# Loading the entries of the late expert blocks through Sync, by a row number held in a register

### Which function is being tuned?

```python
x = layernorm(x + mamba(x))                 # (2, 2048, 256)
# the experts
router_probs = softmax(x @ Wr)
expert_idx = argmax(router_probs)           # one of 8 for each token
p_max = max(router_probs)
def expert_mlp(w1, b1, w2, b2):             # 256 -> 1024 -> 256
    h = gelu(x @ w1 + b1)
    return h @ w2 + b2
out = p_max * (output of the token's own expert)
x = layernorm(x + out)
```

### Which lines change?

The indirect gathers of the entries of blocks 8 to 38 leave GpSimd's loop. In their place Sync, after its last expert load and once the table is complete, reads for each late block the first row number out of `idx_i` into a register and issues a plain transfer of the 128 rows from there. All 31 count on one semaphore, and GpSimd waits once for all 31 ahead of the row gather of block 8.

```diff
-        g_entry = [sem(f"entries_gathered{n}") for n in range(2)]
+        g_entry = sem("late_entries_loaded")
@@ sync, after the last expert loads
             expert_dma(sp, s_late[5], 5, (1,))
             expert_dma(sp, s_late[6], 6)
             expert_dma(sp, s_late[7], 7)
+            sp.wait_ge(s_route, 1)
+            for c in range(STATIC, BLOCKS):
+                slot = sp.value_load(idx_i[0:1, c - STATIC:c - STATIC + 1], min_val=0, max_val=SLOTS - P)
+                sp.dma_start(entries[:, c, :], slots[bass.ds(slot, P), :]).then_inc(g_entry, 16)
@@ gpsimd
             def bstep(i):
-                c = i + AHEAD + 1
-                if STATIC <= c < BLOCKS:
-
-                    wait(pool, s_route, 1)
-                    pool.indirect_dma_start(entries[:, c, :], None, slots,
-                                            bass.IndirectOffsetOnAxis(ap=idx_i[:, c - STATIC:c - STATIC + 1], axis=0),
-                                            bounds_check=SLOTS - 1, oob_is_err=False).then_inc(g_entry[c % 2], 16)
                 c = i + AHEAD
                 if 0 <= c < BLOCKS:
 
-                    if c >= STATIC:
-                        wait(pool, g_entry[c % 2], 16 * ((c - STATIC) // 2 + 1))
+                    if c == STATIC:
+                        pool.wait_ge(g_entry, 16 * (BLOCKS - STATIC))
                     wait(pool, g_r, 4 * (c - ROWS) + 2)
                     pool.indirect_dma_start(xg[c % ROWS], None, x1_rows[:, :], entry(c),
                                             bounds_check=limit_in, oob_is_err=False).then_inc(g_x[c % ROWS], 16)
```

### What does the profiler show before the change?

How to read it: one execution, slowest core, us unless ns; L and a number is a source line. 1 busy time by engine, 2 the same in 40 slices (tenths; PEclk the granted TensorE clock), 3 DMA queues, 4 the chain that set the end, 5 groups by cost and what they waited for, 6 DMA issues and landing times. The chain is left out here.

```text
span 755.4 us, 15002 instructions
## 1 busy us (share of the span) xinstructions
PE 690.7 (91%) x4956; PEld 568.6 (75%) x4956; DVE 519.2 (69%) x1492; ACT 450.3 (60%) x1092; POOL 459.7 (61%) x470
## 2 busy tenths in 40 slices
PE   6678999999999999999998619999999999999992
PEld 4565777777777777677775418999999999999991
DVE  2768999999999999999997551444444444444432
ACT  2558888989889898888997413333433334333330
POOL 1046676677877777767887442556666666666431
PEclk9889999999999999999999957999999999999997
DMA  8980000000003101021002108211011110111100
GB/s 270 342 287 1 1 1 2 30 23 22 29 15 112 55 19 29 23 77 30 21 18 55 24 15 275 79 39 43 29 41 30 37 43 29 43 32 35 36 1 1
DMA packets 33869, 43.27 MB, mean 57 GB/s; under 512 B 7709, under 2 KB 28961, under 8 KB 33666
## 3 DMA queue, kind: packets, MB, share of 16 engines
q1 hardware_dynamic: 28034, 32.92, 13.3%
q0 software_dynamic: 5760, 9.38, 4.4%
HBM read 33.60 MB, written 9.60 MB: 57 GB/s over the span
## 5 line engine op out<-in xcount | busy, mean ns | idle before, releaser
L1177 DVE SCALAR_TENSOR_TENSOR arena<-bank,arena 128x128 f32<-128x128 f32 x576 | 155.7, 342 | 11.6 <-ACT arena L904 11.6
L839 PE MATMUL bank<-arena 128*128 128x128 f32 x1248 | 148.2, 277 | 0.0
L839 PEld LDWEIGHTS bank<-arena 128*128 128x128 f32 x1248 | 145.1, 195 | 0.1
L518 POOL TENSOR_TENSOR one_pass<-arena 128x1024 fp32r<-128x1024 f32 x64 | 120.1, 1896 | 38.7 <-ACT arena L889 38.7
L851 PE MATMUL bank<-arena 128*128 (+1 forms) x624 | 141.0, 379 | 0.0
L1009 ACT ACTIVATE arena<-bank,arena 128x128 f32<-128x128 f32 x312 | 89.3, 370 | 84.5 <-PE bank L839 84.5
L851 PEld LDWEIGHTS bank<-arena 128*128 128x128 f32 x624 | 115.6, 190 | 14.1
L639 PEld LDWEIGHTS bank<-arena 128*128 128x128 f32 x768 | 94.5, 196 | 17.0 <-issue 14.2
L639 PE MATMUL bank<-arena 128*128 128x131 f32 x768 | 96.2, 282 | 5.6 <-DVE arena L1177 5.6
L1330 DVE TENSOR_TENSOR arena<-bank,arena 128x256 f32<-128x256 f32 x39 | 16.6, 425 | 100.8 <-PE bank L851 100.8
L508 POOL TENSOR_TENSOR arena<-arena 128x512 f32<-128x512 f32 x32 | 33.4, 1043 | 77.3 <-ACT arena L941 77.3
(11 more groups left out here) (164 smaller groups left out, 1208.7 us busy)
## 6 DMA issues: line engine op xcount, KB each, us to landing
arena<-in_L_ffn_W SPq DMA_DIRECT2D x16, 1024.0 KB, 9.8
arena<-in_L_attn_u SPq DMA_DIRECT2D x16, 256.0 KB, 5.3
arena<-in_L_attn_u SPq DMA_DIRECT2D x32, 128.0 KB, 2.1
x_rows<-arena SPq DMA_DIRECT2D x32, 128.0 KB, 1.7
arena<-in_L_attn_in_proj_w SPq DMA_DIRECT2D x1, 1280.0 KB, 9.5
arena<-in_L_ffn_b SPq DMA_DIRECT2D x1, 1024.0 KB, 10.4
arena<-x_rows,arena POOLq DMA_INDIRECT x39, 2.9
out<-arena POOLq DMA_INDIRECT x39, 2.5
```

Source lines behind the costliest of these rows:

```text
L518: pool.tensor_tensor(ub[part], heads(values_, c, P), masks[:, M_LE, :].unsqueeze(1) .broadcast_to([P, NH, P]), ALU.mult).then_inc(q_ub, 1)
L839: mm = pe.matmul(bank[(1, 6)[p] + m // 4][:, (m % 4) * P:(m % 4 + 1) * P], w1_cur[p][:, k, m * P:(m + 1) * P], xgT[p][:, k, :], start=(k = ...
L1177: dve.scalar_tensor_tensor(out=cv[p][:, m, :], in0=conv_in(m, k, P), scalar=cw_sb[:, m, k:k + 1], in1=cv[p][:, m, :], op0=ALU.mult, op1=AL ...
```

### How long did it take before?

| what | value |
| --- | --- |
| time, median of three | 757.38 us |
| profiled execution: time, span | 757.28 us, 755.4 us |
| granted TensorE clock, mean | 0.964 |
| TensorE busy, whole span | 690.7 us (91%) |
| GpSimd busy, whole span | 459.7 us (61%) |
| TensorE busy from 480 to 700 us | all of the 220 us |
| entry gathers on GpSimd (L565), 31 | 52.4 us busy, 1.69 us each |
| the first block's first product (L839), after 14.6 us of idle time | 6.24 us for 32 matmuls |
| the same of the second and all later blocks | 3.74 us for 32 matmuls |
| the two steps of the power on GpSimd (L587, L589) | 0.23 and 0.57 us |
| the normalisation on VectorE (L1341) | 0.41 us |
| table of the late blocks complete (VectorE) | 448.3 us |

### Faster or slower?

New time over old: 1.0201, so slower.

The changed kernel takes 772.53 us (median of six runs, 769.76 to 774.6) against 757.24 us for the kernel before (six runs, 753.59 to 759.02): a ratio of 1.0201, 95% interval 1.0174 to 1.0228, slower by about 15 us. The interval has 2% in it and lies well clear of no change.

A forecast was written before the change was run, and what follows sets the result against it. TensorE sets the pace in the expert stage, but GpSimd's wait for all 31 loads would idle it ahead of block 6: 757.4 + 19.1 (idle) + 2.5 (slower first product) = 779 us, range 764 to 795.

The forecast's parts named there:

- buys almost nothing: Expert stage: GpSimd's entry gathers, about 52 us busy, run beside TensorE's back-to-back products, so removing them gains almost nothing.
- The predicted chain: GpSimd's release to block 6's first product: two DMA issues 2.9 us, power and normalisation 1.3, copy 1.2, together about 5.6.
- the time until all loads have landed: Sync's loop after the last expert load: 31 blocks at 1.45 us end at 509.3, last landing 3 us later, 512.3.
- Cold clock after the gap: Block 6's first product on TensorE after idling: 2.5 us added, from an earlier product taking 6.24 us instead of 3.74.
- The strongest way to the other side: Sync overlaps register loads with issues, under 0.85 us a block; entries there by 493, time stays 757.3 us; same: chance 0.08.

### Why was the prediction right on the course of events and too high on the size?

The prediction was 779 us, with a range of 764 to 795, for 757.4 before: 21.6 us lost. Measured were 15.3 us (772.53 - 757.24).

**The main cause.** In the changed kernel Sync loads the entries of 31 blocks one after another, at 1.10 us for the usual one and 1.22 on average, and GpSimd waits for all 31 ahead of a power that VectorE needs before it copies w1 of block 6 for TensorE. GpSimd was held until 506.98, 18.35 us, and TensorE stood idle for 11.47 us and ran the next product 2.4 us slower. With GpSimd waiting at that place for only the first 8 loads, for the other 23 eight blocks later, and all else as in the changed kernel, the time was 757.25 us, that of the kernel before within 0.2%. The wait for all is what costs, not the loads.

**GpSimd's gathers were worth nothing where they stood.** It was predicted that taking them off buys almost nothing, since TensorE had no idle gap after the second block. This held: with the gathers gone and the wait short, the ratio to the kernel before was 1.0009 (0.9998 to 1.0020).

**Where the wait bites.** The predicted chain, from GpSimd's wait through row gather, scatter, power, normalisation and copy to block 6's first product, appeared step by step. From GpSimd's release to that product "about 5.6" us were predicted, though the three terms given for it (2.9, 1.3 and 1.2) add up to 5.4; the rows give 512.17 - 506.98 = 5.2.

**The term that was mis-sized is the time until all loads have landed.** The prediction had 1.45 us a block, 31 blocks and 3 us of landing, 47.9 us after the last expert load was issued. Measured from the same point (465.30 + 1.57 = 466.87) to GpSimd's release it was 40.1 us: 38.0 until the last issue ended, 1.22 us a block, then 2.1. So 7.0 of the 7.8 us too many lie in the step. It had been put together from a plain issue (0.5 us), a register load (about 0.8 from load to assertion, read from TensorE's), its check, and address arithmetic. The 0.8 was misread: in the rows of TensorE's register load in the kernel before, the first starts of load and assertion, 509.6 and 510.4, give 0.8, but the longest of the 31 loads took 481 ns against a median of 301, and the last starts, 726.8 and 727.4, give 0.6. The rows have no other check than the assertion, which takes 18 ns, so nothing was to be added for one. On Sync, in the changed kernel, load to assertion was 0.7 us the first time (466.9 to 467.6) and 0.5 the last (503.8 to 504.3), with about 0.2 for the address (504.3 to 504.5) and 0.34 for the issue. One more register load in each step, tried by itself, lengthened the loop by 16.1 us over 30 steps, 0.54 us each. So the idle gap was 11.5 us where 19.1 were predicted.

The page "DMA: Bandwidth & Descriptors" of the Trainium skill, section "Latency and other measured facts", puts the floor of such a register load at about 600 ns. The trace differs: Sync's additional load cost 0.54 us here, a little below that floor, and the measurement decides.

**Cold clock after the gap.** The prediction added 2.5 us for the product behind the gap, from the first product of the stage, which took 6.24 us after an idle stretch of 14.6. The row shows 6.12 us in place of 3.74, so 2.4. That the two agree so well is partly luck: behind 14.2 to 14.7 us of idle time, that first product of the stage took between 5.47 and 6.42 us in the traces of the six kernels. The granted clock in these stretches of the changed kernel (the columns are the stretch, its length, busy time of TensorE, its weight loads, VectorE, ScalarE and GpSimd, then clock, DMA share and GB/s; an x stands before a number of instructions):

```profile
480.00:500.00 20.00, 20.00 (x138) 18.72 (x137) 6.68 (x16) 7.62 (x26) 4.14 (x6) 1.00 0.11 15
500.00:512.00 12.00, 0.70 (x5) 0.37 (x3) 1.57 (x4) 0.37 (x1) 4.41 (x5) 0.64 0.11 22
512.00:516.00 4.00, 3.83 (x18) 3.86 (x19) 2.89 (x7) 0.00 (x0) 3.17 (x5) 0.50 0.20 66
516.00:530.00 14.00, 14.00 (x93) 13.08 (x93) 4.56 (x11) 5.33 (x18) 4.96 (x6) 0.96 0.12 40
```

The clock was full before the gap, fell in it, and stood at 0.50, the 1.2 GHz level, for the first four microseconds of work after it. From 530 to 700 us it was 1.00 again.

The page "TensorE: Matmul & The Clock Gate" of the Trainium skill, section "Part 1: The HAM clock gate", states that there are just these two rates, half and full; the values 0.64 and 0.96 above are then means of stretches with both. By that rule, the trace agrees: the stretch of 512 to 516 stands at exactly 0.50, and that of 480 to 500 at 1.00.

**The sum.** Gap and clock make 11.5 + 2.4 = 13.9 us of the measured 15.3 (772.53 - 757.24). The profiled span grew by 15.9 us. The prediction has nothing for the other 2.0, which brought its number nearer by chance. They had arisen by the second block, whose first product began 1.8 us later (first the line of the kernel before, then that of the changed one):

```profile
462.52 3.74 PE L839 MATMUL bank<-arena 128*128 128x128 f32 x32
```

```profile
464.30 3.74 PE L836 MATMUL bank<-arena 128*128 128x128 f32 x32
```

Long before, in the Mamba stage, the granted clock was lower in the first 60 us and in the next 60. The first two lines are of the kernel before, the last two of the changed one:

```profile
0.00:60.00 60.00, 41.37 (x275) 33.38 (x276) 31.44 (x103) 28.95 (x63) 12.78 (x22) 0.89 0.84 283
60.00:120.00 60.00, 56.41 (x428) 41.04 (x426) 56.50 (x161) 49.89 (x99) 37.76 (x31) 1.00 0.01 2
```

```profile
0.00:60.00 60.00, 41.50 (x263) 33.03 (x263) 30.85 (x100) 26.55 (x56) 11.36 (x21) 0.85 0.84 283
60.00:120.00 60.00, 57.34 (x431) 42.02 (x430) 54.72 (x155) 50.11 (x102) 37.29 (x31) 0.97 0.01 2
```

The change edits nothing that runs there. The kernel in which GpSimd waited for 24 loads showed the same (0.86 and 0.97); those with 8 loads in the first group, with fixed row numbers and with two register loads showed 0.89 and 1.00, like the kernel before. That the lower clock cost the 2 us is not shown. Two of the changed kernel's six runs had a span of 768.0 us at a mean clock of 0.957 and 0.958, where the profiled one had 771.3 at 0.950, so the loss may be one that comes and goes between runs of the same kernel. Whether it does, or has to do with the kernels, was not tried, and stays open. It concerns about 2 us and not the main cause.

**The strongest way to the other side** that the prediction named was a Sync loop with under 0.85 us a block, with the time unchanged. It was right as a condition: with row numbers fixed in the program, and so no register load, a step took 0.67 us on average and the time was 756.67 us. With the register load it was not met: 1.22 us.

### What carries over to other kernels?

A wait for a whole batch costs what the last of the batch takes, and in an engine's sequence it also holds back what stands behind it and has nothing to do with the batch. Before work moves from an engine with time to spare to a queue that runs in series, multiply the step by the count and compare the end with the first moment at which someone needs the result; here 31 steps of 1.22 us were too many, a wait for the first 24 still left a gap of 3.6 us, and one for 8 left none. The price of a step is best read from the median or from late instances in the trace, as the first instance can be the slow one. If a batch is wanted, give the part that is needed first a semaphore of its own and wait for its full count: the page "DMA: Bandwidth & Descriptors" of the Trainium skill, section "Why a DMA increments its semaphore by 16 and not by 1", says that a partial count on a semaphore shared by transfers in flight doesn't tell which have landed; no run here shows that, since all of them wait for full counts.

### What did the runs show that had not been expected?

GpSimd lost 31 gathers of 52.4 us busy in all, but its busy time fell only by 29.9 us (459.7 to 429.8). The row gather took over 21.2 us of it (45.3 us busy before, 66.5 after), and the scatter the other 1.3 (42.1 and 43.4). The line of the row gather before, and after (ns min/median/max, first and last start):

```profile
L574 POOL DMA_INDIRECT arena<-x_rows,arena x39: 997/1005/1938, 451.5 to 704.6; - x39
```

```profile
L571 POOL DMA_INDIRECT arena<-x_rows,arena x39: 1002/1945/1960, 454.0 to 720.4; - x39
```

Its median rose from 1.0 to 1.95 us, which is the median that the entry gather had before (1.94). In both kernels this is the indirect transfer that comes first after the power; why the first one is longer is not shown. It cost nothing that the runs can tell: the kernel in which GpSimd waited first for 8 loads alone has it too (66.8 us busy) and took 757.25 us.

The product behind a gap lost little more behind a long gap than behind a short one: after 3.6, 11.5 and 27.9 us of idle time the product took 5.44, 6.12 and 6.56 us in place of 3.74, so 1.7, 2.4 and 2.8 us more. Each is one trace, and behind almost equal idle stretches (14.2 to 14.7 us) the same product took 5.47 to 6.42 us, so that the loss grows at all with the gap is not shown.
